# Attention masks of score pass 1 as contraction rows of the stacked operands

### Which function is being tuned?

```python
scores = jnp.einsum('bhid,bhjd->bhij', q, k) * attn_scale       # 16 heads of 16
scores = jnp.where(j >= i, scores, -jnp.inf)                    # block 1
attn = jax.nn.softmax(scores, axis=-1)
out = jnp.einsum('bhij,bhjd->bhid', attn, v)
...
scores = jnp.einsum('bhqd,bhkd->bhqk', qh, kh) * scale          # block 2: q is x, k and v are the context
scores = jnp.where(dist[None, None] > WINDOW, -jnp.inf, scores) # WINDOW = 64
...
out = jnp.einsum('bnkd,bnk->bnd', y_sel, w)                     # block 3: top 2 of 8 gated experts
...
x = _layernorm(x + block(x))                                    # after each of the three
```

### What does the change do?

The four tiled matmuls of `fine_mask` and their loaded masks are gone. The stacks get 26 mask rows in the place of 3, made of powers of two, which form the whole mask in the matmul of `scores` itself; the contraction there goes from 99 rows to 124. GpSimd draws the rows at the start, and a DMA copies them into `marks`. The rows of the maxima move ahead of the mask rows, pass 1 now contracts over them too, and DMAs set them to zero again before a stack's next use. The max transpose is 128 columns of weights wide in place of 32. The other steps keep their turns.

```diff
-KS = TERMS * HD + MR
+GROUP = 5
+RISE = (-37, -11, 15, 41, 67)
+FALL = (60, 34, 8, -18, -44)
+MASK_ROWS = 26
+HALF_ROWS = MASK_ROWS // 2
+TS = TERMS * HD
+KS = TS + 2 + MASK_ROWS
 SYNC_PLAN = {
-    ("load_marks",): (2,),
+    ("load_marks", 0): (7,),
+    ("load_marks", 1): (16,),
 GPSIMD_PLAN = {
+    ("draw_causal",): (1,),
+    ("set_constants",): (7,),
+    ("draw_band",): (9,),
...
+        drawn = sb("drawn", [2 + MASK_ROWS, 4, P], BF16)
-        negmax_hl = [sb(f"negmax_hl{i}", [P, 2, HEADS], BF16) for i in (1, 2)]
+        negmax_hl = [sb(f"negmax_hl{i}", [P, P // HEADS, HEADS], BF16) for i in (1, 2)]
...
+            def load_marks(i):
+                for n in (2 * i, 2 * i + 1):
+                    sp.wait_ge(marks_drawn[n], DRAWN[n])
+                sp.dma_start(marks[TS:, 2 * i:2 * i + 2], drawn[:, 2 * i:2 * i + 2]).then_inc(marks_in[i], 16)
...
-                    [(ident_b[:], ident_bf), (mask_sb[:], masks), (ident_f[:], ident)],
+                    [(ident_b[:], ident_bf), (ident_f[:], ident)],
...
+            def clear_q(p):
+
+                sp.wait_ge(scoresT[0], UNITS * (2 * p - 2))
+                dst = stack["q"][TS:TS + 2, p % 2].rearrange("r h n -> r (h n)").rearrange("r (x n) -> r x n", n=4 * P)
+                sp.dma_start(dst, idle_b[0:2, None, :].broadcast_to([2, HEADS // 2, 4 * P]))\
+                    .then_inc(cleared["q"][p % 2], 16)
+
+            def clear_x1(k):
+
+                sp.wait_ge(scoresT[1], UNITS * (k - 3))
+                dst = stack["x1"][TS:TS + 2, k % 4].rearrange("r h n -> r (h n)").rearrange("r (x n) -> r x n", n=4 * P)
+                sp.dma_start(dst, idle_b[0:2, None, :].broadcast_to([2, HEADS // 4, 4 * P]))\
+                    .then_inc(cleared["x1"][k % 4], 16)
...
                 elif step == "stack_q":
+                    if which[0] == 0 and p >= 2:
+                        clear_q(p)
                     stack_q_or_k(sp, 2 * p, which[0])
...
                 elif step == "stack_x1":
+                    if which[0] == 0 and k >= 4:
+                        clear_x1(k)
                     stack_x1(k, which[0])
...
                     if i == 0:
+                        wait(pe, cleared["q"][ring], 16 * (k // 4))
                         pe.wait_ge(stacked["q"][ring], 16 * TERMS * (k // 4 + 1))
                     else:
+                        wait(pe, cleared["x1"][k % 4], 16 * (k // 4))
                         pe.wait_ge(stacked["x1"][k % 2], 16 * TERMS * (k // 2 + 1))
...
-                    pe.matmul(bank[:, a * P:(a + 1) * P], stacked_rows(q, slice(0, KS), k, h),
-                              stacked_rows(kk, slice(0, KS), k, h), start=True, stop=False, skip_group_check=True)
+                    mm = pe.matmul(bank[:, a * P:(a + 1) * P], stacked_rows(q, slice(0, KS), k, h),
+                                   stacked_rows(kk, slice(0, KS), k, h), start=True, stop=True)
+                mm.then_inc(scores[i], 1)
...
-            def fine_mask(i, k, u):
-
-                if (i, k, u) == (0, 0, 0):
-                    pe.wait_ge(consts_in[0], 16 * CONSTANTS[0])
-                bank = bank_s[u % 2]
-                for r in range(P // MB):
-                    rows, c = slice(MB * r, MB * (r + 1)), MB * PART_MASKED[i][r]
-                    mm = pe.matmul(bank[rows].rearrange("p (a n) -> p a n", a=HPU)[:, :, c:c + MB], ident_b[:, rows],
-                                   mask_sb[:, i, None, :].broadcast_to([P, HPU, MB]), start=False, stop=True,
-                                   tile_position=(0, MB * r), skip_group_check=True)
-                mm.then_inc(scores[i], 1)
-
-            def max_transpose(i, k):
+            def max_transpose(i, k):
+                if k == 0:
+                    pe.wait_ge(consts_in[0], 16 * CONSTANTS[0])
+                    pe.wait_ge(negmax_set, 2)
                 pe.wait_ge(max_lo[i], k + 1)
                 take("s0")
-                pe.transpose(bank_s[0].bitcast(BF16)[0:2 * HEADS, 0:P],
+                pe.transpose(bank_s[0].bitcast(BF16)[:, 0:P],
...
         @block.gpsimd
         def _(pool):
             pool.memset(idle_b[:], 0.0).then_inc(idle_set, 1)
-            pool.memset(mhalf[:], -0.5).then_inc(mhalf_set, 1)
-            pool.memset(val2[:], 0.0).then_inc(val2_set, 1)
...
+            def draw(n, step, keep, base, row, column, fill):
+
+                pool.wait_ge(marks_drawn[n], step)
+                pool.affine_select(out=drawn[:, n], in_=drawn[:, n], compare_op=keep, fill=fill, base=base,
+                                   pattern=[[column, P]], channel_multiplier=row).then_inc(marks_drawn[n], 1)
+
+            def draw_causal():
+
+                r0 = 2 * GROUP
+                for n in range(2):
+                    pool.memset(drawn[:, n], 0.0).then_inc(marks_drawn[n], 1)
+                for a in range(1, GROUP + 1):
+                    draw(0, a, ALU.not_equal, r0 - a, -GROUP, 1, 2.0 ** RISE[a - 1])
+                    if a < GROUP:
+                        draw(1, a, ALU.not_equal, r0 - a, -GROUP, 1, -2.0 ** FALL[a])
+                draw(1, GROUP, ALU.is_gt, r0, -GROUP, 1, -2.0 ** FALL[0])
+                draw(0, GROUP + 1, ALU.is_ge, -2, 1, 0, 0.0)
+                draw(1, GROUP + 1, ALU.is_ge, -2, 1, 0, 1.0)
...
```

More of the change, by code:

```diff
@@ L85 @@
     ("scores", 0, 0): (54, 79, 131, 171, 281, 349, 438, 558, 682, 826, 1029, 1081, 1219, 1365, 1527, 1578),
-    ("fine_mask", 0, 0): (55, 82, 133, 187, 285, 350, 441, 561, 683, 829, 1033, 1085, 1221, 1373, 1537, 1588),
     ("scores", 0, 1): (62, 84, 134, 188, 288, 354, 455, 565, 687, 843, 1054, 1117, 1250, 1370, 1530, 1625),
-    ("fine_mask", 0, 1): (65, 91, 138, 191, 290, 356, 461, 566, 693, 849, 1056, 1128, 1267, 1375, 1556, 1628),
     ("scores", 0, 2): (68, 100, 152, 216, 294, 372, 459, 617, 730, 865, 1057, 1126, 1287, 1457, 1562, 1644),
-    ("fine_mask", 0, 2): (70, 102, 158, 218, 297, 376, 474, 624, 748, 873, 1061, 1130, 1300, 1477, 1565, 1651),
     ("scores", 0, 3): (72, 103, 165, 223, 302, 379, 475, 660, 742, 867, 1067, 1159, 1288, 1489, 1572, 1658),
-    ("fine_mask", 0, 3): (74, 105, 168, 227, 305, 385, 480, 663, 749, 874, 1073, 1163, 1308, 1492, 1583, 1668),
     ("max_transpose", 0): (92, 121, 200, 245, 343, 428, 526, 696, 803, 942, 1106, 1185, 1354, 1508, 1630, 1789),
@@ L107 @@
     ("scores", 1, 0): (308, 390, 493, 571, 714, 845, 984, 1114, 1244, 1409, 1548, 1739, 1811, 1927, 2015, 2078),
-    ("fine_mask", 1, 0): (312, 393, 499, 573, 717, 848, 995, 1116, 1247, 1410, 1550, 1743, 1821, 1937, 2021, 2081),
     ("scores", 1, 1): (320, 402, 496, 586, 769, 903, 986, 1191, 1329, 1412, 1712, 1754, 1816, 1929, 2017, 2082),
     ("scores", 1, 2): (325, 404, 510, 588, 779, 905, 1007, 1193, 1331, 1421, 1714, 1768, 1832, 1969, 2038, 2088),
-    ("fine_mask", 1, 1): (327, 409, 500, 590, 773, 915, 996, 1196, 1335, 1416, 1716, 1761, 1822, 1938, 2022, 2085),
-    ("fine_mask", 1, 2): (329, 414, 516, 598, 781, 917, 1014, 1197, 1340, 1427, 1719, 1775, 1851, 1974, 2057, 2116),
     ("scores", 1, 3): (339, 422, 517, 622, 800, 934, 1028, 1218, 1348, 1463, 1737, 1776, 1886, 1971, 2040, 2111),
-    ("fine_mask", 1, 3): (341, 427, 527, 623, 804, 946, 1032, 1223, 1355, 1472, 1740, 1781, 1890, 1975, 2063, 2117),
     ("max_transpose", 1): (360, 448, 546, 665, 817, 968, 1074, 1262, 1396, 1493, 1760, 1801, 1912, 2002, 2072, 2135),
@@ L266, in decoder_layer @@
     assert NB % 4 == 0
-    CONSTANTS = (3, 3, 4)
+    CONSTANTS = (2, 3, 4)
     with ExitStack() as ctx:
@@ L289, in decoder_layer @@
         ident_b = sb("ident_b", [P, P], BF16)
-        mask_sb = sb("mask_sb", [P, 2, MB], BF16)
         iota_sb = sb("iota_sb", [P, E])
@@ L306, in decoder_layer @@
         rest["ctx"] = ctxT_sb
-        stack = {n: sb(f"stack_{n}", [KS + 2, 2, HEADS, 2 * P], BF16) for n in ("q", "k", "ctx")}
-        stack["x1"] = sb("stack_x1", [KS + 2, 4, HEADS, P], BF16)
+        stack = {n: sb(f"stack_{n}", [KS, 2, HEADS, 2 * P], BF16) for n in ("q", "k", "ctx")}
+        stack["x1"] = sb("stack_x1", [KS, 4, HEADS, P], BF16)
         idle_b = sb("idle_b", [P, 4 * P], BF16)
-        marks = sb("marks", [KS + 2, 4, P], BF16)
+        marks = sb("marks", [KS, 4, P], BF16)
+        drawn = sb("drawn", [2 + MASK_ROWS, 4, P], BF16)
         def stacked_rows(name, rows, k, h):
@@ L379, in decoder_layer @@
         bout_ready = sem("bout_ready")
-        marks_in = sem("marks_in")
+        marks_drawn = [sem(f"marks_drawn{n}") for n in range(4)]
+        marks_in = [sem(f"marks_in{i}") for i in (1, 2)]
+        negmax_set = sem("negmax_set")
         marks_set = sem("marks_set")
@@ L390, in decoder_layer @@
         stacked = {n: [sem(f"stacked_{n}{i}") for i in range(2)] for n in stack}
+        cleared = {"q": [sem(f"cleared_q{i}") for i in range(2)], "x1": [sem(f"cleared_x1{i}") for i in range(4)]}
         out_written = [sem(f"out_written{i}") for i in range(2)]
@@ L447, in decoder_layer @@
         GATE_STEPS = 5
```

(58 more changed lines are left out.)

### Where does the old version spend its time?

One profiled execution on the slowest core, in us unless ns is written; L12 is line 12 of the kernel. 1 busy time (PEld: TensorE's weight loads), 2 busy tenths in 40 slices (PEclk: granted clock), 3 DMA queues, 4 the chain that ended last, 5 costly groups with the idle time before them and its releaser, 6 DMA issues.

```text
span 351.8 us, 10627 instructions; the slowest of 8 cores (342.0 to 351.8 us)
## 1 busy us (share of the span) xinstructions
PE 331.3 (94%) x3764; PEld 262.4 (75%) x3764; DVE 274.5 (78%) x621; ACT 191.5 (54%) x457; POOL 235.1 (67%) x456
## 2 busy tenths in 40 slices
PE   7889798899899999999999999999999999999993
PEld 3567567577687778878878888787787887778772
DVE  4896685567689887888898788977988888775874
ACT  2432926357475666775635756655736675456330
POOL 4433759467857786987587586778767887665331
PEclk9996989589999999999999999999999999999998
DMA  6687768535546543354363344634101142100001
GB/s 170 200 222 208 223 189 174 122 87 148 150 133 192 149 128 98 99 150 109 100 169 108 91 115 130 166 86 135 58 2 49 49 111 73 48 3 16 19 15 45
DMA packets 48589, 39.89 MB, mean 113 GB/s; under 512 B 6937, under 2 KB 45977, under 8 KB 48537
## 3 DMA queue, kind: packets, MB, share of 16 engines
q1 hardware_dynamic: 45081, 36.07, 37.9%
q10 hardware_dynamic: 3456, 3.15, 3.2%
HBM read 11.67 MB, written 2.10 MB: 39 GB/s over the span
## 4 chain that ended last, share of the span: by engine, by line
PE 70%; DVE 11%; issue 7%; DMA 5%; SPq 2%; POOL 2%; ACT 1%; POOLq 0%; DVEq 0%; ACTq 0%
PE bank_l L750 9%; PE bank_s L639 8%; PE bank_t L671 8%; PE bank_o L685 7%; PE bank_l L605 6%; PE bank_l L769 6%; PE bank_s L650 4%; PE bank_l L713 4%; PE bank_o L694 3%; PE bank_s L713 3%; PE bank_l L618 3%; DMA stack_x<-part_x 2%; PE bank_x L701 2%; DVE negmax L969 2%; DMA bout_sb<-in_b_out 2%
## 5 line engine op out<-in xcount | busy, mean ns | idle before, releaser
L969 DVE TENSOR_REDUCE negmax<-bank_s 128x4 f32<-128x512 f32 x128 | 85.9, 684 | 22.1 <-PE bank_s L650 20.8
L887 ACT ACTIVATE probs<-bank_t 128x512 f32<-128x512 f32 x128 | 74.7, 599 | 28.9 <-PE bank_t L671 20.5
L1155 POOL TENSOR_SCALAR_AFFINE_SELECT probs<-probs 128x512 f32<-128x512 f32 x64 | 42.0, 663 | 21.6 <-ACT probs L887 21.6
L685 PE MATMUL bank_o<-probs,val 128*32 128x128 f32 x1024 | 42.2, 280 | 0.0
L1160 POOL TENSOR_SCALAR_AFFINE_SELECT probs<-probs 128x256 f32<-128x256 f32 x64 | 27.5, 429 | 9.0 <-ACT probs L887 8.8
L1176 POOL TENSOR_SCALAR vareps<-meanvar 128x1 f32<-128x1 f32 x48 | 12.9, 269 | 29.1 <-DVE meanvar L1009 29.0
L769 PE MATMUL bank_l<-wo_sb,hid 128*128 128x256 f32 x128 | 31.1, 385 | 1.1 <-ACT hid L935 0.7
L605 PE MATMUL bank_l<-xT_hl,wqkv_hl 128*128 128x256 f32 x192 | 30.1, 301 | 1.1 <-DVE wqkv_hl L947 0.7
L1179 POOL TENSOR_TENSOR rstd<-vareps,mhalf 128x1 f32<-128x1 f32 x48 | 27.8, 580 | 4.0
L639 PE MATMUL bank_s<-stack_k,stack_q 99*128 99x128 bf16 x256 | 26.5, 232 | 4.0 <-issue 2.6
L650 PE MATMUL bank_s<-mask_sb,ident_b 128*32 128x128 bf16 x512 | 28.1, 231 | 0.0
(11 more groups left out here) (102 smaller groups left out, 771.0 us busy)
## 6 DMA issues: line engine op xcount, KB each, us to landing
stack_q<-part_q SPq DMA_DIRECT2D x48, 128.0 KB, 2.6
stack_ctx<-part_ctx SPq DMA_DIRECT2D x48, 128.0 KB, 2.4
stack_x<-part_x SPq DMA_DIRECT2D x96, 64.0 KB, 2.0
stack_k<-part_k ACTq DMA_DIRECT2D x24, 128.0 KB, 2.9
stack_k<-part_k SPq DMA_DIRECT2D x24, 128.0 KB, 2.6
xT_sb<-in_xT SPq DMA_DIRECT2D x8, 256.0 KB, 3.7
xtok_sb<-in_x SPq DMA_DIRECT2D x8, 256.0 KB, 4.4
ctxT_sb<-in_ctxT SPq DMA_DIRECT2D x8, 256.0 KB, 4.1
```

The lines of the kernel that those rows point to most:

```text
L685: mm = pe.matmul(bank_o[VW * a:VW * a + VW, u * P:(u + 1) * P], val[:, k % 4, HPU * u + a, :], probs[:, u, a, :], start=True, stop=True, t ...
L887: act.activation(probs[:, u].rearrange("p a n -> p (a n)"), bank_t[u % 2][:], ACT.Exp, scale=SCALE).then_inc(exped[i], 1)
L969: dve.tensor_reduce(negmax[i][:, HPU * u:HPU * (u + 1)], bank_s[u % 2][:].rearrange("p (a n) -> p a n", a=HPU), AX_X, ALU.max, negate=True ...
L1155: pool.affine_select(out=pr, in_=pr, compare_op=ALU.is_ge, fill=0.0, base=0, pattern=[[0, HPU], [-1, P]], channel_multiplier=1).then_inc(m ...
```

### What were the times without the change?

| | |
|---|---|
| time, median of 3 runs | 350.18 us (348.47 to 361.69) |
| profiled execution | 353.55 us, span 351.8 us |
| TensorE matmuls (PE) | 331.3 us busy, 94% of the span |
| VectorE (DVE) | 274.5 us, 78% |
| GpSimd (POOL) | 235.1 us, 67% |
| ScalarE (ACT) | 191.5 us, 54% |
| granted TensorE clock, mean of each core | 0.968 to 1.000 |

### What happened to the run time?

New time over old: 1.0101, so slower.

| | before | after |
|---|---|---|
| time, median of 17 runs each | 352.27 us | 354.54 us |
| ratio, 95% interval | | 1.0101 (1.0071 to 1.0132) |
| span of the profiled execution | 351.8 us | 352.3 us |
| PE busy | 331.3 us, 94% | 315.5 us, 90% |
| POOL busy | 235.1 us, 67% | 251.9 us, 72% |

The change made the kernel slower by 1%: the interval leaves out 1, and stays under 2%. The ratio leaves out a few disturbed runs, which the medians of the table hold.

A forecast was written before the change was run, and what follows sets the result against it. The prediction took TensorE as the limit in the middle of the run: 350.2 - 12 (mask steps) + 5 (late start) = 343.2, stated as 343.5 us, with a range of 335 to 351 us.

The forecast's parts named there:

- the mask steps gone from TensorE: Mid-run on TensorE: deleting the 128 fine mask steps takes 7 to 14 us from TensorE, taken as 12.
- 124 rows for 99, wide max transpose: On TensorE: the deeper contraction and wider max transpose stream the same 128 columns, so both were priced at nothing.
- clearing the maxima's rows: On the DMA queues: the row clears ride on queues with slack, priced at nothing.
- the late start: At the start: GpSimd's drawing and the waiting SyncE queue leave about 5 us of late start.
- a late start isn't given back: Over the whole run: a kernel limited by TensorE doesn't get back the about 5 us of late start.
- three parts: At the start: GpSimd done near 17 us, SyncE queue slipping about 7 us, VectorE's setup absorbing 2 us.
- GpSimd was to be done near 17 us: GpSimd at the start: causal pair about 4 us, constants 2, band pair about 8, done near 17 us.
- 0.31 us for each select: GpSimd's mask drawing: a 128-column select estimated at 0.31 us, from 663 ns for 512 columns and 429 for 256.
- the SyncE queue's wait for the drawing: SyncE at the start: it waits for the band drawing before issuing the first stack rows, slipping about 7 us.
- VectorE absorbed: Before the first row maxima, at 23.79 us: VectorE's own setup absorbs 2 us of the queue's slip.

### Why was the prediction wrong?

It said 343.5 us, 335 to 351, a gain of 7 us out of 12 saved on TensorE and 5 lost at the start. The change cost 1%, and its 354.5 us lie outside that range. **The main cause is the start: GpSimd draws the mask rows with 36 small selects before it does its part of the first sequences, and so the whole run begins 9.7 us late.** With the rows loaded from memory in place of the drawing, and all else of the change kept, the kernel took 344.5 us against 350.6; the drawing alone, put on the kernel before, made that one slower by 11.2 us (361.75 us).

The sum, each term measured as the step from one kernel to the next: the kernel before without its mask steps (340.73 us), the changed kernel with its rows loaded and without the clears (341.93), the same with the clears (344.54), and the changed kernel as it is. The steps add up by construction. The last column has the same steps at the last pass 2 matmul, as the median of the cores.

| | foreseen | measured, time | at the last pass 2 matmul |
|---|---|---|---|
| the mask steps gone from TensorE | -12 | -9.8 (350.55 to 340.73 us) | -8.4 |
| 124 rows for 99, wide max transpose | 0 | +1.2 (341.93 - 340.73), within the intervals | 0.0 |
| clearing the maxima's rows | 0 | +2.6 (344.54 - 341.93) | +2.5 |
| the late start | +5 | +9.6 (1.0101 x 350.55 - 344.54) | +9.8 |
| together | -7 | +3.6 | +3.9 |

Of the 10.6 us between the forecast and the measured change, 4.6 are the start, 2.6 the clears, 2.2 the mask steps and 1.2 the rest.

- **That a late start isn't given back** was right, and shown: with the drawing alone on the kernel before, the pass 2 matmuls were 9.5 to 9.9 us late at the first, at the last and at every 64th between.
- **The 5 us was the step that failed most.** It had three parts. GpSimd was to be done near 17 us, by 0.31 us for each select; it was done at 20.4. Windows of GpSimd's drawing after the change, in the first pair of marks, in the second, and in the second while VectorE copied marks (length, busy us and count of the selects, granted clock, DMA share, GB/s):

```profile
1.60:4.70 3.10, 2.99 (x12) 1.00 0.85 188
8.50:13.70 5.20, 5.15 (x17) 1.00 0.40 137
13.70:19.50 5.80, 5.80 (x7) 1.00 0.17 45
```

  Alone the selects followed each other every 0.25 us, less than estimated. In the last window seven took 0.83 us each, while VectorE's copies of 1.2 to 1.3 us ran (5.70 of the 5.80 us busy): the single selects that ran beside a copy took 1.27 us, to the end of that copy. That is about 4 us more for the seven than alone, which covers the 3.4 us by which GpSimd was late. In "SBUF — State Buffer", section "Who interferes with whom", the Trainium skill has VectorE's copies in a 2-port mode and GpSimd share a port pair that one of them holds for a whole instruction; the trace agrees.
- **The way of the delay was wrong too.** The prediction took the SyncE queue's wait for the drawing as what holds the start. With that wait moved behind the first stack rows, the queue issued them at 11.4 us, and the first score still came at 30.2 us, against 31.3. GpSimd's own lateness is enough: in that kernel it cuts the third terms at 20.4 us and later, ScalarE's queue stands 9.0 us behind that, and TensorE 7.0 behind ScalarE. The Trainium skill, "PSUM — Partial Sum Buffer", section "Engine vs sequencer instructions", calls ScalarE's queue a strict FIFO, which is what is seen.
- **VectorE absorbed 0.6 us of the slip, not 2.** The first row maximum moved from 23.8 to 32.9 us, 9.1 of the 9.7. Before, VectorE's mark copies ran until 23.0 us and then `rest_q`, a step for later sequences, came ahead of the maximum. After, the copies were done by 24.8 us, but `rest_q` still came ahead, and waited for ScalarE's `part_q`, which was as late as the first score:

```profile
31.25 0.84 ACT L866 ACTIVATE part_q<-bank_l,bqk_sb 128x256 bf16<-128x256 f32 x2 [4.97 <-DMA stack_q<-part_q]
32.13 0.88 DVE L1089 SCALAR_TENSOR_TENSOR rest_q<-bank_l,bqk_sb,part_q 128x256 f32<-128x256 f32 x2 [7.31 <-ACT part_q L866]
32.92 1.28 DVE L995 TENSOR_REDUCE negmax<-bank_s 128x4 f32<-128x512 f32 x2
```

- **Part of the start is the clock.** TensorE, idle from 17.4 to 24.3 us, came back at the lower of its two levels. Windows after the change (length, then PE, PEld, DVE, ACT and POOL busy with counts, then the granted clock, DMA share and GB/s):

```profile
17.00:20.00 3.00, 0.38 (x2) 0.00 (x0) 2.45 (x2) 0.00 (x0) 3.00 (x5) 1.00 0.01 2
20.00:24.00 4.00, 0.00 (x0) 0.00 (x0) 1.58 (x2) 0.78 (x2) 2.67 (x5) 0.60 0.28 73
24.00:28.00 4.00, 3.61 (x16) 3.35 (x17) 0.82 (x1) 0.49 (x2) 1.96 (x1) 0.55 0.67 189
```

  The lower level, 1.2 GHz, is a granted clock of 0.5. The six matmuls of the second value projection took 1.62 us, and 0.94 before; the eighteen behind them 3.08, and 2.38 before: 1.4 us together. Over the whole run the mean granted clock was 0.973 on the median core, against 0.988 before and 0.981 with the rows loaded; what that costs is inside the 9.6 us and isn't split off.
- **The mask steps** were worth 9.8 us, not 12. The trace bears out that they were dear (16.8 us by matmul starts). But their tiled neighbours, the matmuls of the probabilities, became dearer by 3.3 us once they stood alone, and TensorE's idle time between matmuls grew by 4.5 us. In "TensorEngine Tiling (Array Packing)", section "Key Properties", the Trainium skill says that a change of tiling mode drains TensorE. By that rule two kinds of tiled steps side by side would share one change; the 3.3 us fit that, but no run here shows it by itself.
- **The clears** were put on a queue "with slack", at no cost. Leaving them out gave back 2.6 us. Over stretches SyncE issues without a gap, at 0.68 us for each clear. The time is lost early: by 116 us, with four or five clears run, the whole of it is there, and the later ones add nothing. TensorE's wait for the maxima is hardly shorter without the clears (2.9 us for 3.6); a wait of pass 1 for stack rows near 60 us, 2.0 us on the median core, is gone. The path from a clear to TensorE stays open.

### What carries over to other kernels?

Price work at the head of a program by what each in-order queue does next, not by the queue that waits on it by name: follow GpSimd's later steps through ScalarE to TensorE. Here, with TensorE the limit behind it, none of a late start was given back. Constants that a single small DMA can bring aren't worth 36 instructions of an engine that the first results need. A queue with slack on average can have none where it matters: here the early clears cost 2.6 us and the later ones nothing, so ask at which place in the run an added issue has others close behind it.

### What did the runs show of the hardware?

- Small selects on GpSimd (28 x 128, bf16) start 0.25 us apart, and take 1.27 us each beside a VectorE copy; the copies themselves took 1.89 and 2.18 us in the kernel before, beside other GpSimd work, and 1.33 and 1.31 after, though they copied 28 rows and not 3 or 5.
- Contraction over 124 rows costs TensorE what 99 did: 222 to 227 ns for one matmul of pass 1 on the mean, and 224 to 232 before. The kernel before without its mask steps and the changed one with loaded rows and no clears reach the last pass 2 matmul at the same 307.3 us.
- Matmuls on column tiles of 32 can cost more when other tiled matmuls next to them go: 38.1 us in place of 34.8 for the same 1,024.
